# Two layer norms and the gate rounding on ScalarE, and a shorter chain of small steps in the quantisers

**Trace summary.** One profiled execution on the slowest core, in us unless ns is written; L12 is line 12 of the kernel. 1 busy time (PEld: TensorE's weight loads), 2 busy tenths in 40 slices (PEclk: granted clock), 3 DMA queues, 4 the chain that ended last, 5 costly groups with the idle time before them and its releaser, 6 DMA issues.

```text
span 863.7 us, 13094 instructions
## 1 busy us (share of the span) xinstructions
PE 648.3 (75%) x3560; PEld 490.6 (57%) x3588; DVE 737.2 (85%) x1735; ACT 494.8 (57%) x1046; POOL 433.6 (50%) x501
## 2 busy tenths in 40 slices
PE   0622466898889798979798979898989889773542
PEld 0110325786768576767676767676777767451321
DVE  3779795258799999999999999999999998999663
ACT  1153732375766666667676757585767675663421
POOL 2222521135464656565655656564646473756433
PEclk9955778999999999999999999999999999795765
DMA  8478301120101011110101110111101010110100
GB/s 326 177 324 292 131 0 50 35 61 14 49 20 55 27 50 43 31 45 30 43 30 43 30 43 30 43 36 37 43 30 32 19 48 3 49 31 0 31 13 13
DMA packets 17821, 51.96 MB, mean 60 GB/s; under 512 B 2880, under 2 KB 3712, under 8 KB 16880
## 3 DMA queue, kind: packets, MB, share of 16 engines
q1 hardware_dynamic: 17488, 50.92, 17.4%
q10 hardware_dynamic: 288, 0.52, 0.2%
HBM read 47.10 MB, written 4.33 MB: 60 GB/s over the span
## 4 chain that ended last, share of the span: by engine, by line
DVE 44%; PE 27%; issue 17%; POOL 5%; ACT 3%; DMA 2%; DVEq 1%; SPq 1%; POOLq 0%; ACTq 0%
DVE arena L841 9%; PE bank L1317 8%; PE bank L1372 6%; PE bank L1310 4%; DVE ln_st L772 3%; PE bank L1363 3%; PE bank L1445 2%; DVE arena L784 2%; DVE arena L1010 2%; DVE qa_am L812 2%; POOL ln_rstd L425 1%; DVE qu_dx L828 1%; DVE qo_dx L828 1%; DVE arena L979 1%; DVE arena L1109 1%
## 5 line engine op out<-in xcount | busy, mean ns | idle before, releaser
L1363 PE MATMUL bank<-arena,w 128*128 128x256 f32 x512 | 126.7, 394 | 0.0
L1372 PE MATMUL bank<-arena,w 128*128 128x256 f32 x512 | 120.5, 391 | 0.5 <-ACT arena L603 0.5
L1363 PEld LDWEIGHTS bank<-arena,w 128*128 128x128 f32 x512 | 98.4, 197 | 14.8 <-issue 0.5
L1372 PEld LDWEIGHTS bank<-arena,w 128*128 128x128 f32 x512 | 98.3, 197 | 14.1 <-ACT arena L603 0.7
L423 POOL TENSOR_TENSOR ln_ve<-ln_mv,eps_ln 128x2 f32<-128x2 f32 x64 | 13.8, 216 | 164.0 <-DVE ln_mv L777 164.0
L1297 PE MATMUL bank<-ident,arena 128*128 128x128 f32 x448 | 68.2, 283 | 30.1 <-DVE arena L784 14.2
L1445 PE MATMUL bank<-tern_wm,qTm 128*128 128x512 bf16 x228 | 69.7, 403 | 27.7 <-DVE arena L1010 17.6
L483 POOL TENSOR_TENSOR arena<-arena,row_nm 128x1024 f32<-128x1024 f32 x32 | 76.2, 2382 | 6.9 <-ACT junk_u L664 6.9
L1297 PEld LDWEIGHTS bank<-ident,arena 128*128 128x128 f32 x448 | 51.1, 145 | 40.6 <-issue 33.1
L841 DVE TENSOR_SCALAR arena<-arena,qa_qs 128x256 f32<-128x256 f32 x96 | 71.0, 806 | 0.0
L1317 PE MATMUL bank<-arena 128*128 128x256 f32 x256 | 61.5, 383 | 3.1 <-DVE arena L859 3.1
(11 more groups left out here) (209 smaller groups left out, 1713.9 us busy)
## 6 DMA issues: line engine op xcount, KB each, us to landing
arena<-rows_d SPq DMA_DIRECT2D x32, 384.0 KB, 3.8
arena<-wa_dram SPq DMA_DIRECT2D x12, 768.0 KB, 10.1
arena<-x_dram SPq DMA_DIRECT2D x16, 256.0 KB, 2.6
arena<-rows_d SPq DMA_DIRECT2D x16, 256.0 KB, 3.4
out_dram<-arena SPq DMA_DIRECT2D x16, 256.0 KB, 2.1
arena<-Wc_dram SPq DMA_DIRECT2D x1, 3072.0 KB, 14.3
arena<-wm_dram SPq DMA_DIRECT2D x1, 2048.0 KB, 7.8
w<-W_dram SPq DMA_DIRECT2D x2, 1024.0 KB, 8.8
```

The source lines that it names most:

```text
L1363: last = te.matmul(bank[3 - q % 2][:, m * S:(m + 1) * S], w1[:, k, (2 * q + m) * P:(2 * q + m + 1) * P], h2T[:, k, :], start=k == 0, stop= ...
L1372: last = te.matmul(bank[3][:, c * S:(c + 1) * S], w2[:, k, c * P:(c + 1) * P], g[:, k, :], start=k == 0, stop=k == HC - 1)
```

**Timings so far.**

- time, median of 3: 865.04 us
- profiled execution's span: 863.7 us
- VectorE busy: 737.2 us (85%)
- TensorE matmul busy: 648.3 us (75%)
- ScalarE busy: 494.8 us (57%)
- GpSimd busy: 433.6 us (50%)
- chain that ended last: VectorE 44%, TensorE 27%, issue 17%, GpSimd 5%, ScalarE 3%

**Computes.**

```python
def _act_quant(x):
    scale = 127.0 / jnp.clip(jnp.max(jnp.abs(x), axis=-1, keepdims=True), 1e-05)
    return jnp.clip(jnp.round(x * scale), -128, 127) / scale
def _bitlinear(x, w, nw, b=None):
    xn = x * rsqrt(mean(square(x)) + 1e-08) * nw
    y = _act_quant(xn) @ _weight_quant(w).T
...
h = _layernorm(x, ln1_g, ln1_b) * (1.0 + g1) + be1
x = x + a1 * attention(h)
h = _layernorm(x, ln2_g, ln2_b) * (1.0 + g2) + be2
x = x + a2 * gelu(gelu(h @ W1 + b1) @ W2 + b2)
...
mx = _layernorm(x) * (1 + sc_msa) + s_msa
i = _bitlinear(mx, wi, ni)
f = sigmoid(_bitlinear(mx, wf, nf))
i = silu(i) * (1 - f)
o = scan(i, f)                       # h = f * h + i, along the tokens
g = _bitlinear(mx, wg, ng)
o = _rmsnorm(o, gn, 1e-05) * silu(g)
x = x + g_msa * _bitlinear(o, wo, no_)
mlp_in = _layernorm(x) * (1 + sc_mlp) + s_mlp
gate, y = split(_bitlinear(mlp_in, wm1, nm1))
x = x + g_mlp * _bitlinear(silu(gate) * y, wm2, nm2)
```

**Patch.** The norms of layer norm 1 and 2 become activations of ScalarE, out = rstd * x + shift, with shift = -mean * rstd made on GpSimd. The rounding of the three gate inputs becomes activations too. Each of these parts keeps its place in SCHEDULE, on another engine's walk. The quantiser's five small steps on VectorE become three: the constants are folded into the scale of the sum of squares and into the weights' step, and the floor (fl) is made on GpSimd. The gates no longer make f from th on VectorE: th is transposed, and the copy from PSUM applies 0.5 * th + 0.5. The diff, cut to its core:

```diff
+        FLOOR = 1e-5 / 127.0
+        SQ = {"D": FLOOR * D ** -0.5, "H": FLOOR * H ** -0.5}
+        EPS = {"ln12": EPS1, "ln34": 1e-6, "D": SQ["D"] ** 2 * D * 1e-8, "H": SQ["H"] ** 2 * H * 1e-8, "o": 4 * D * EPS1,
+               "zero": 0.0}
...
+            def ln_affine(b, k):
+
+                _, mv, ve, r = LN[k]
+                neg, shift = SHIFT[k]
+                wait(pool, s[f"ln{k}_moments"], b, 2, 2)
+                wait(pool, s[NORMED[k][0]], b.back(1))
+                gp.tensor_tensor(ve[:, :], mv[:, :, 1], eps_col["ln12"][:, :], ALU.add).then_inc(s[f"rstd{k}"], 1)
+                gp.tensor_tensor(neg[:, :], eps_col["zero"][:, :], mv[:, :, 0], ALU.subtract)
+                wait(pool, s[f"rstd{k}"], b, 1, 3)
+                gp.tensor_tensor(r[:, :], ve[:, :], neg_half[:, 0:T], ALU.pow).then_inc(s[f"rstd{k}"], 1)
+                wait(pool, s[f"rstd{k}"], b, 2, 3)
+                gp.tensor_tensor(shift[:, :], neg[:, :], r[:, :], ALU.mult).then_inc(s[f"rstd{k}"], 1)
 
             def q_rstd(b, k, eps, n=1):
 
-                q = QN[k]
-                rstd(b, q["ss"][:, :], s[f"q{k}_ss"], n, n, eps, q["ve"], q["r"], s[f"q{k}_r"], f"q{k}_steps", 5)
+                q, ready = QN[k], s[f"q{k}_r"]
+                wait(pool, s[f"q{k}_ss"], b, n, n)
+                wait(pool, s[f"q{k}_steps"], b.back(1), 3, 3)
+                gp.tensor_tensor(q["ve"][:, :], q["ss"][:, :], eps[:, :], ALU.add).then_inc(ready, 1)
+                wait(pool, ready, b, 1, 3)
+                gp.tensor_tensor(q["r"][:, :], q["ve"][:, :], neg_half[:, 0:T], ALU.pow).then_inc(ready, 1)
+                wait(pool, ready, b, 2, 3)
+                if k == "a":
+                    gp.tensor_tensor(q["rw"][:, :, :], q["r"][:, :].unsqueeze(1).broadcast_to([P, 3, T]),
+                                     wmean_ifg[:, :].unsqueeze(2).broadcast_to([P, 3, T]), ALU.mult)
+                gp.tensor_tensor(q["fl"][:, :], q["ve"][:, :], q["r"][:, :], ALU.mult).then_inc(ready, 1)
 
...
-            def sum_squares(k_, src, after, ak, an, ss, ready, used):
+            def sum_squares(k_, src, after, ak, an, ss, ready, used, un=3, scale=SQ["D"]):
                 def part(b):
                     wait(act, s[after], b, ak, an)
-                    wait(act, s[used], b.back(1), 1, 2)
+                    wait(act, s[used], b.back(1), 1, un)
                     for k in range(T):
-                        last = sc.activation(junk[k_][:, k, :], src(k), ACT.Square, accum_out=ss[:, k:k + 1])
+                        last = sc.activation(junk[k_][:, k, :], src(k), ACT.Square, scale=scale, accum_out=ss[:, k:k + 1])
                     last.then_inc(s[ready], 1)
...
             def evac_f(b):
+
                 wait(act, s["fT_mm"], b)
                 wait(act, s["oT_ready"], b.back(1))
-                sc.activation(flat(fT), bank[4][:, :], ACT.Copy).then_inc(s["fT_ready"], 1)
+                sc.activation(flat(fT), bank[4][:, :], ACT.Copy, bias=0.5, scale=0.5).then_inc(s["fT_ready"], 1)
+
+            def normed(k, src, out, turned_, ready):
+                def part(b):
+                    wait(act, s[f"rstd{k}"], b, 3, 3)
+                    wait(act, s[turned_], b.back(1))
+                    for j in range(T):
+                        last = sc.activation(out[:, j, :], src(b)[:, j, :], ACT.Identity, bias=SHIFT[k][1][:, j:j + 1],
+                                             scale=LN[k][3][:, j:j + 1])
+                    last.then_inc(s[ready], 1)
+                return part
+
+            def round_ifg(j):
+                def part(b):
+                    wait(act, s["qa_steps"], b, 3, 3)
+                    for h in range(T):
+                        last = sc.activation(z3[j][:, h, :], z3[j][:, h, :], ACT.Identity, bias=round_col[:, 0:1],
+                                             scale=QN["a"]["qs"][:, j, h:h + 1])
+                    last.then_inc(s["z3q_ready"], 1)
+                return part
...
+            parts["ln1_norm"](Batch(0, 0))
             parts["hT"](Batch(0, 0))
...
-            def normed(b, k, src, out, ready):
-                _, mv, _, r_ = LN[k]
-                wait(dve, s[f"rstd{k}"], b, 2, 2)
-                for j in range(T):
-                    last = ve.tensor_scalar(out[:, j, :], src[:, j, :], mv[:, j, 0:1], r_[:, j:j + 1], ALU.subtract, ALU.mult)
-                last.then_inc(ready, 1)
-
...
-            def scales(b, k, J, wm, width=D):
+            def scales(b, k, J, step=None):
 
 
                 q, steps_ = QN[k], s[f"q{k}_steps"]
-                r2 = q["r"][:, :].unsqueeze(1).broadcast_to([P, J, T])
                 wait(dve, s[f"q{k}_am"], b, J, J)
 
                 for name, n in SCALES_USED[k]:
                     wait(dve, s[name], b.back(1), n, n)
-                wait(dve, s[f"q{k}_r"], b, 2, 2)
-                ve.scalar_tensor_tensor(out=q["ar"][:, :, :], in0=q["am"][:, :, :], scalar=width ** 0.5, in1=r2,
-                                        op0=ALU.mult, op1=ALU.mult).then_inc(steps_, 1)
-                wait(dve, steps_, b, 1, 5)
-                ve.tensor_scalar(q["dx"][:, :, :], q["ar"][:, :, :], 1e-5, 1.0 / 127.0, ALU.max, ALU.mult).then_inc(steps_, 1)
-                wait(dve, steps_, b, 2, 5)
-                ve.reciprocal(q["inv"][:, :, :], q["dx"][:, :, :]).then_inc(steps_, 1)
-                ve.tensor_tensor(q["dq"][:, :, :], q["dx"][:, :, :], wm, ALU.mult).then_inc(steps_, 1)
-                wait(dve, steps_, b, 3, 5)
-                ve.scalar_tensor_tensor(out=q["qs"][:, :, :], in0=q["inv"][:, :, :], scalar=width ** 0.5, in1=r2,
-                                        op0=ALU.mult, op1=ALU.mult).then_inc(steps_, 1)
+                wait(dve, s[f"q{k}_r"], b, 3, 3)
+                ve.scalar_tensor_tensor(out=q["dx"][:, :, :], in0=q["am"][:, :, :], scalar=1.0 / 127.0,
+                                        in1=q["fl"][:, :].unsqueeze(1).broadcast_to([P, J, T]),
+                                        op0=ALU.mult, op1=ALU.max).then_inc(steps_, 1)
+                wait(dve, steps_, b, 1, 3)
+                if J == 1:
+                    ve.scalar_tensor_tensor(out=q["dq"][:, 0, :], in0=q["dx"][:, 0, :], scalar=step, in1=q["r"][:, :],
+                                            op0=ALU.mult, op1=ALU.mult).then_inc(steps_, 1)
+                else:
+                    ve.tensor_tensor(q["dq"][:, :, :], q["dx"][:, :, :], q["rw"][:, :, :], ALU.mult).then_inc(steps_, 1)
+                ve.reciprocal(q["qs"][:, :, :], q["dx"][:, :, :]).then_inc(steps_, 1)
 
             def rounded(b, k, j, z, ready):
 
                 q = QN[k]
...
             def forget(b):
 
                 wait(dve, s["th_ready"], b)
-                wait(dve, s["fT_mm"], b.back(1))
-                ve.tensor_scalar(f, th, 0.5, 0.5, ALU.mult, ALU.add).then_inc(s["f_ready"], 1)
-
                 wait(dve, s["si_ready"], b)
                 wait(dve, s["ipT_mm"], b.back(1))
                 ve.scalar_tensor_tensor(out=ip, in0=th, scalar=1.0, in1=si, op0=ALU.subtract, op1=ALU.mult).then_inc(s["ip_ready"], 1)
...
             def fT_mm(b):
-                wait(pe, s["f_ready"], b)
-                turned(bank[4], f, s["fT_mm"])
+                wait(pe, s["th_ready"], b)
+                turned(bank[4], th, s["fT_mm"])
```

More of the change, by code:

```diff
@@ L117, in build_program @@
         magic_col = sb("magic_col", [P, 1])
-        EPS = {"ln12": EPS1, "ln34": 1e-6, "D": D * 1e-8, "H": H * 1e-8, "o": 4 * D * EPS1}
+        round_col = sb("round_col", [P, 1])
+        FLOOR = 1e-5 / 127.0
+        SQ = {"D": FLOOR * D ** -0.5, "H": FLOOR * H ** -0.5}
+        EPS = {"ln12": EPS1, "ln34": 1e-6, "D": SQ["D"] ** 2 * D * 1e-8, "H": SQ["H"] ** 2 * H * 1e-8, "o": 4 * D * EPS1,
+               "zero": 0.0}
         eps_col = {k: sb("eps_" + k, [P, T]) for k in EPS}
@@ L146, in build_program @@
         wmean_ifg = sb("wmean_ifg", [P, 3])
+        wstep = sb("wstep", [P, 3])
         arena0 = sb("arena0", [P, 14752])
@@ L189, in build_program @@
             LN[k] = (sm(f"ln{k}_st", [T, 6]), sm(f"ln{k}_mv", [T, 2]), sm(f"ln{k}_ve", [T]), sm(f"ln{k}_rstd", [T]))
+        SHIFT = {k: (sm(f"ln{k}_neg", [T]), sm(f"ln{k}_shift", [T])) for k in (1, 2)}
         QN = {}
@@ L194, in build_program @@
                          am=sm(f"q{k}_am", [j, T]), ar=sm(f"q{k}_ar", [j, T]), dx=sm(f"q{k}_dx", [j, T]),
-                         inv=sm(f"q{k}_inv", [j, T]), qs=sm(f"q{k}_qs", [j, T]), dq=sm(f"q{k}_dq", [j, T]))
+                         inv=sm(f"q{k}_inv", [j, T]), qs=sm(f"q{k}_qs", [j, T]), dq=sm(f"q{k}_dq", [j, T]),
+                         fl=sm(f"q{k}_fl", [T]), rw=sm(f"q{k}_rw", [j, T]))
         so_ss, so_ve, so_r = sm("so_ss", [T]), sm("so_ve", [T]), sm("so_r", [T])
@@ L202, in build_program @@
         z3 = [take2(1, T, D) for _ in range(3)]
-        si, th, sg, f = take2(1, T, D), take2(1, T, D), take2(1, T, D), take2(1, T, D)
+        si, th, sg = take2(1, T, D), take2(1, T, D), take2(1, T, D)
```

(57 more changed lines are left out.)

8 lines of the change are left out of this document (2 added, 6 removed).

**Effect.** Faster: a run takes 4.4% less time than it did.

The changed kernel took 827.82 us, the median of 4 runs (827.29 to 828.27), against 865.39 us (864.44 to 866.54, 4 runs) of the kernel before on the same chip: a ratio of 0.9562, with a 95% interval of 0.9548 to 0.9575. It is 37.6 us faster; the profiled execution's span fell from 863.7 to 825.4 us, by 38.3 us.

The account below looks back on a forecast made before the run. VectorE was taken to bound the steady loop, then TensorE after the change: at 92% busy, the 600 us stretch takes 556 us, 44 us less, plus a few us from fill and drain, giving about 815 us, range 786 to 842 us.

Parts of the forecast that it names:

- the loop was bound by VectorE: Steady loop, 200 to 800 us: VectorE busy 571.7 of 600 us sets the pace, with TensorE 60 us behind.
- VectorE would lose 175 us: Whole kernel: VectorE loses some 175 us of work, 11 us in each of 16 batches, about 145 us in the stretch.
- The norms, the rounding and the gates' f step: Work taken from VectorE: layer norms 43.6 us, gate rounding 71.0 us, step making f from th 10.5 us; together 125 us.
- the long duration of the floor step: Quantisers of u and o: scaled floor step, 1199 and 842 ns, expected at 0.2 us; saves 27 us over 32 steps.
- the dropped steps: Quantisers on VectorE: two small steps less in each of 64 calls, at 0.18 us, save another 23 us.
- ScalarE would gain 65 us: ScalarE: 160 added activations of 128x256 from SBUF at about 409 ns, 65 us in all, some 54 us in the stretch.
- the gain would end at TensorE, 92% busy, with 44 us in the stretch: From 200 to 800 us: TensorE, 512 us, becomes fullest; at 92% busy the stretch takes 556 us, 44 us less.
- fill and drain would give a few us more: Outside the 200 to 800 us stretch: fill and drain give a few us more, for about 815 us.
- The way to a slower kernel: ScalarE's order: rounding waiting for VectorE's scales delays GELUs, 5 us in each of 16 batches, about 890 us; slower: chance 0.05.

**Why the prediction was right in its time, and where its steps were not.**

The prediction said 815 us, with 786 to 842 us, and faster with a chance of 0.93. The kernel took 827.8 us against 865.4 us. Below, the cadence is the mean time from one batch to the next, by the starts of the maximum over u (the product of gate and value in the last MLP), which each of the 16 batches has once; the fill is the time up to the first of them. The 15 intervals hold part of the drain: the first ten take 41.8 us each before and 38.0 us after.

**Main cause.** Before the change VectorE set the pace of the steady loop (96% busy from 400 to 600 us, with a cadence of 39.24 us), and TensorE did not: with 12 of TensorE's matmuls left out of every batch (3.7 us of its busy time, 5.4 us by the rows of these matmuls) the old kernel's cadence was 39.17 us. The change took 125.3 us of busy time from VectorE, and the cadence fell to 35.97 us, which gives 49.1 us over 15 batches. Some 11.1 us of that were lost again, because the first batches came later. It is the norms and the rounding on ScalarE that pay: with the rounding alone put back on VectorE the cadence was 37.31 us (20.1 us lost over 15 batches, 846.2 us in all), and with norms and rounding both back, so that only the shorter quantiser steps and the gates without their own f step were left, the kernel took 870.1 us, 0.54% slower than before. The 23.9 us between these two are by difference the norms'. Up to 12.4 us of them may belong to three stalls of VectorE that only the kernel with both put back had, and whose cause is open; the norms were not run by themselves.

**That the loop was bound by VectorE** held, by the cut of TensorE's work just named.

**That VectorE would lose 175 us** was mis-sized: it lost 125.3 us of busy time, and 139 us by the sum of its groups' rows, in which overlapping instructions count twice. The norms, the rounding and the gates' f step left as counted. The mistake is in the small steps, where 27 us were booked for the long duration of the floor step in the quantisers of u and of the output o (1199 ns for u; by the rows it is 26 us) and 23 us for the dropped steps. The duration was not the step's own: it was a wait for GpSimd. In the kernel before:

```profile
304.74 1.27 POOL L478 TENSOR_TENSOR arena<-arena,row_nm 128x512 f32<-128x512 f32 x1 [1.97 <-DVE arena L802]
304.77 1.27 DVE L828 TENSOR_SCALAR qu_dx<-qu_ar 128x2 f32<-128x2 f32 x1
```

So it is in 15 of the 16 batches: the step starts 0.03 us after GpSimd's product and takes as long. In the last batch no GpSimd instruction runs beside it, and it takes 0.17 us. The timeline after the change, all engines:

```profile
425.56 0.15 DVE L872 SCALAR_TENSOR_TENSOR qu_dx<-qu_am,qu_fl 128x2 f32<-128x2 f32 x1
...
425.72 1.27 POOL L507 TENSOR_TENSOR arena<-arena,row_nm 128x512 f32<-128x512 f32 x1 [3.01 <-DVE arena L850]
425.75 1.26 DVE L877 SCALAR_TENSOR_TENSOR qu_dq<-qu_dx,wstep,qu_r 128x2 f32<-128x2 f32 x1
```

The floor step now takes 0.15 us. The next small step starts 0.03 us after a GpSimd product of 1.27 us and ends with it, so it takes the 1.26 us. Over the kernel the group of u's new second step takes 19.1 us, as the floor step did (19.2 us). The step that negates the score maximum went from 6.3 to 16.6 us in the same way. The sum over all rows of the four quantisers' small steps fell from 85.8 to 59.6 us, by 26 us where 50 were booked. The Trainium skill (SBUF — State Buffer, "SBUF: two separate sides") calls the port pair that VectorE and GpSimd share an exclusive lock, held for a whole instruction, which VectorE needs for an instruction in a two-port mode or with two inputs from SBUF. The rows agree: the new step has two such inputs and took 1.26 us beside GpSimd, against 0.22 us in the last batch, where nothing ran beside it, and an operation that reads one input from PSUM (u = value times gate, 0.74 us) ran through beside GpSimd.

**That ScalarE would gain 65 us** was near in sum only because the instructions overlap: it gained 72.1 us of busy time, and 83.7 us by the rows of the new activations. The price of one was wrong: 409 ns came from a square without a scale or bias from memory, and the new activations have both as columns and took 591 and 599 ns. The Trainium skill (ScalarE: Activation LUTs, "What ACT_TABLE_LOAD costs") gives 186 ns + 0.833 ns an element and about 93 ns for each such operand, an estimate of 585 ns here; the trace agrees. The nearer row of the kernel before was the copy of hT, with both operands, at 559 ns.

**That the gain would end at TensorE, 92% busy, with 44 us in the stretch,** gave a good number by an argument that held only in part, and so partly by luck. The 15 intervals gave 49.1 us, and TensorE was 94% busy from 400 to 600 us (88% from 200 to 800 us, with part of the drain in it). But leaving out the same 12 matmuls in each batch of the changed kernel (4.3 us of TensorE's busy time, 5.2 us by their rows) shortened the cadence by only 0.58 us, to 35.39 us, and by 0.47 us over the first ten intervals. Moving one norm behind another part on ScalarE, with no work removed anywhere, shortened it by 0.58 us too, and by 0.85 us over the first ten. So TensorE's work alone is not the limit. What sets the cadence after the change is read from the trace as a ring of in-order hand-overs through TensorE, ScalarE, VectorE and GpSimd, in which ScalarE works without idle time from the squares of u at 408.2 us to the last GELU of the first MLP matmul at 422.8 us. In support of it, the norm of layer norm 1 moved out of that string of ScalarE as well, again with no work removed, brought the kernel from 806.2 to 796.8 us. The Trainium skill (Perfetto Trace Analysis, "Identifying the Most-Contended Engine") warns that the busy share of matmuls is a poor measure of how near TensorE is to its limit and names the busy share of the weight loads and the share of peak FLOPs in its place. The trace agrees in this: the weight loads were busy 151.3 of 200 us, 76%, while matmuls showed 94%, and the cadence could still be shortened without taking work from TensorE.

**That fill and drain would give a few us more** was the step that failed outright: the fill took 11.1 us, where about 6 us of gain were in the forecast. In the order the norm of layer norm 2 stands ahead of the copy of hT, the transposed output of layer norm 1, which the q, k and v matmuls read. While the norm was VectorE's this didn't matter; on ScalarE hT, and with it the q matmuls, waits for a norm that waits for GpSimd. With that norm moved behind hT, the first maximum of u returned from 270.3 to 258.5 us, and the kernel took 806.2 us. That one place in the order cost 21.6 us by the medians and 20.7 us by the profiled spans: 11.8 us in the fill, 8.6 us in the 15 intervals, 0.3 us after them. It is more than the whole distance of 12.8 us to the forecast.

**The way to a slower kernel,** that a rounding on ScalarE holds the GELUs behind it, happened in small: from 200 to 700 us TensorE waited 8.5 us for the rounding on ScalarE and 8.3 us for GELUs. In the same stretch of the kernel before it had waited 25.9 us for roundings of VectorE in front of the same transposes. The sum of its price doesn't come out: 5 us in each of 16 batches are 80 us, which makes 945 us and not the 890 us that the prediction gives.

**What to carry to other kernels.**

When a part moves to another engine, read what stands behind it in that engine's order and what the part itself waits for: the instructions behind it inherit its wait. A place that was harmless on one engine cost 21.6 us on the other, and moving the part by two places in the list got it back. Busy shares name the engine to relieve, but here, with three of the four above 80%, the next limit was a ring of hand-overs: measure it by cutting a known amount of one engine's work and reading the cadence and the fill separately. Take the known amount from the rows of the trace with and without the cut, and not from a price times a count: here each of the matmuls had two records, and the price was that of one. A mean over a short pipeline holds part of its drain, so compare the intervals before the drain too. A long duration of a tiny VectorE step is not a price that goes away with the step: look for a GpSimd instruction that ends with it.

**What the runs showed of the hardware that was not expected.**

In the kernel with the small steps alone, VectorE stood still 4.63, 4.47 and 4.97 us in front of the first part that it has in a step (the subtraction of the mean in layer norm 3), which then started at 407.89, 494.34 and 581.49 us: once in every two steps, which is the length of the loop's body, with nothing in the profile to wait for. The kernel before had 0.56 to 0.59 us at the same part, also three times. It fits the loop's jump back, of which the four passes of the loop make three, but what makes it long in this program and not in the others was not tried.
